# GAT and mixture-of-experts on 8 cores: `a` loaded as two rows and turned by one transpose, `W a` as one 130-column product, the spread of the GAT gamma and beta moved behind the second block's values, four more warming transposes

### What is the reference?

```python
# x: 128 graphs x 128 nodes x 128 features; adj: 128 x 128 x 128
def gnn(h, adj, W, a, gamma, beta):          # h = layernorm(x)
    Wh = h @ W
    s1, s2 = Wh @ a[:128, 0], Wh @ a[128:, 0]
    e = s1[:, :, None] + s2[:, None, :]
    e = where(adj > 0, where(e > 0, e, 0.2 * e), -9e15)
    h_prime = softmax(e, axis=2) @ Wh
    return gelu(layernorm(h_prime) * gamma + beta)
x = x + gnn(layernorm(x), adj, W, a, gamma, beta)
x = x + ffn(layernorm(x), ...)               # 8 experts, hidden 256, top 2 by a router
```

### Which lines change?

- `a` is loaded as two rows of 128 on two partitions, and one transpose turns it; before, it was one row of 256 on one partition, turned by two one-column products with the row of ones. The wait on the ones goes away with them.
- `W a` is one product over all 130 columns of `WT_a`, in place of its last two; ScalarE takes columns 128 and 129 of it.
- On TensorE `spread_gnn` moves from ahead of `values.0` to behind `values.1` and its warming words, just ahead of `scores.1`. On ScalarE its copy moves behind `values.1`.
- Two warming words stand where `spread_gnn` was, and two more behind `values.0`: 59 in all.

```diff
 PROGRAM = {
     "PE": """
         warm.0 ... warm.11 turn_W.0 warm.12
-        warm.13 warm.14 warm.15 W_a.0 node_scores.0 spread_gnn.0 values.0 warm.16 warm.17 warm.18 scores.0 warm.19
-        warm.20 warm.21 warm.22 warm.23 warm.24 node_scores.1 lift_W1.0 warm.25 warm.26 values.1 warm.27 warm.28
-        warm.29 warm.30 warm.31 scores.1 probT.0 warm.32 lift_W1.1 project.0 ...
+        warm.13 warm.14 warm.15 W_a.0 node_scores.0 warm.16 warm.17 values.0 warm.18 warm.19 warm.20 warm.21 warm.22
+        scores.0 warm.23 warm.24 warm.25 warm.26 warm.27 warm.28 node_scores.1 lift_W1.0 warm.29 warm.30 values.1
+        warm.31 warm.32 warm.33 warm.34 warm.35 spread_gnn.0 scores.1 probT.0 warm.36 lift_W1.1 project.0 ...
     "ACT": """
-        turn_W.0 node_scores.0 W_a.0 split_W1_hi.0 values.0 spread_gnn.0 split_W1_hi.1 node_scores.1 softmax.0
-        split_W1_lo.0 split_W1_hi.2 probT.0 split_W1_hi.3 values.1 split_W1_lo.1 softmax.1 affine.0 split_W1_lo.2
+        turn_W.0 node_scores.0 W_a.0 split_W1_hi.0 values.0 split_W1_hi.1 node_scores.1 softmax.0 split_W1_lo.0
+        split_W1_hi.2 probT.0 split_W1_hi.3 values.1 spread_gnn.0 split_W1_lo.1 softmax.1 affine.0 split_W1_lo.2
...
-        a_row = sb("a_row", [1, 2 * D])
+        a_rows = sb("a_rows", [2, D])
...
-            scalar.dma_start(a_row[:, :], gnn_a.rearrange("k o -> o k")).then_inc(a_loaded, 16)
+            scalar.dma_start(a_rows[:, :], gnn_a.rearrange("(r d) o -> r (d o)", r=2)).then_inc(a_loaded, 16)
...
                 if stage == "W_a":
                     scalar.wait_ge(Wa_product, 1)
-                    a.copy(Wa_cols, hid_bank[1][:, 256:258]).then_inc(Wa_ready, 1)
+                    a.copy(Wa_cols, hid_bank[1][:, 384:386]).then_inc(Wa_ready, 1)
...
                     pe.wait_ge(w_loaded, 16)
                     pe.wait_ge(a_loaded, 16)
-                    pe.wait_ge(ones_ready, 1)
                     t.transpose(hid_bank[1][:, 0:128], W_sb, ident[:, :])
-                    for r in range(2):
-                        ins = t.matmul(hid_bank[1][:, 128 + r:129 + r], a_row[:, r * D:(r + 1) * D], ones_row[:, 0:1],
-                                       start=True, stop=True)
-                    ins.then_inc(W_turned, 1)
+                    t.transpose(hid_bank[1][:, 128:130], a_rows[:, :], ident[0:2, 0:2]).then_inc(W_turned, 1)
                 if stage == "W_a":
                     pe.wait_ge(WT_copied, 1)
-                    t.matmul(hid_bank[1][:, 256:258], WT_a[:, 0:128], WT_a[:, 128:130], start=True, stop=True).then_inc(Wa_product, 1)
+                    t.matmul(hid_bank[1][:, 256:386], WT_a[:, 0:128], WT_a[:, :], start=True, stop=True).then_inc(Wa_product, 1)
```

More of the change, by code:

```diff
@@ L46 @@
         warm.0 warm.1 warm.2 warm.3 warm.4 warm.5 warm.6 warm.7 warm.8 warm.9 warm.10 warm.11 turn_W.0 warm.12
-        warm.13 warm.14 warm.15 W_a.0 node_scores.0 spread_gnn.0 values.0 warm.16 warm.17 warm.18 scores.0 warm.19
-        warm.20 warm.21 warm.22 warm.23 warm.24 node_scores.1 lift_W1.0 warm.25 warm.26 values.1 warm.27 warm.28
-        warm.29 warm.30 warm.31 scores.1 probT.0 warm.32 lift_W1.1 project.0 warm.33 warm.34 warm.35 warm.36 warm.37
-        warm.38 lift_W1.2 warm.39 warm.40 warm.41 turn_rows.0 warm.42 warm.43 warm.44 warm.45 probT.1 warm.46
@@ new lines @@
+        scores.0 warm.23 warm.24 warm.25 warm.26 warm.27 warm.28 node_scores.1 lift_W1.0 warm.29 warm.30 values.1
+        warm.31 warm.32 warm.33 warm.34 warm.35 spread_gnn.0 scores.1 probT.0 warm.36 lift_W1.1 project.0 warm.37
+        warm.38 warm.39 warm.40 warm.41 warm.42 lift_W1.2 warm.43 warm.44 warm.45 turn_rows.0 warm.46 warm.47
+        warm.48 warm.49 probT.1 warm.50 lift_W1.3 project.1 warm.51 warm.52 ffn_norm.0 warm.53 warm.54 warm.55
+        warm.56 warm.57 warm.58 logits.0 up.0.0 up.0.1 up.0.2 up.0.3 gatesT.0 down.0.0 up.0.4 bias_term.0 up.0.5
@@ new lines @@
+        down.0.1 down.0.2 up.0.6 down.0.3 up.0.7 scores.2 ffn_norm.1 down.0.4 down.0.5 logits.1 up.1.0 down.0.6
+        down.0.7 probT.2 up.1.1 gatesT.1 up.1.2 mix.2 bias_term.1 down.1.0 project.2 up.1.3 up.1.4 up.1.5 down.1.1
+        down.1.2 down.1.3 down.1.4 up.1.6 scores.3 up.1.7 ffn_norm.2 down.1.5 down.1.6 logits.2 down.1.7 probT.3
+        up.2.0 mix.3 up.2.1 gatesT.2 down.2.0 project.3 bias_term.2 up.2.2 up.2.3 down.2.1 up.2.4 down.2.2 up.2.5
+        up.2.6 scores.4 down.2.3 ffn_norm.3 down.2.4 up.2.7 logits.3 down.2.5 down.2.6 up.3.0 gatesT.3 down.2.7
@@ L61 @@
+        up.3.1 probT.4 bias_term.3 down.3.0 mix.4 up.3.2 project.4 up.3.3 down.3.1 down.3.2 up.3.4 up.3.5 up.3.6
+        up.3.7 ffn_norm.4 down.3.3 down.3.4 logits.4 up.4.0 down.3.5 up.4.1 down.3.6 down.3.7 up.4.2 gatesT.4
+        down.4.0 down.4.1 bias_term.4 up.4.3 up.4.4 down.4.2 down.4.3 up.4.5 down.4.4 up.4.6 up.4.7 down.4.5
+        down.4.6 down.4.7
     """,
     "ACT": """
-        turn_W.0 node_scores.0 W_a.0 split_W1_hi.0 values.0 spread_gnn.0 split_W1_hi.1 node_scores.1 softmax.0
```

### What does the profiler show before the change?

The page is one execution under the profiler, slowest core; times in us unless marked ns, Lnnn a source line. Parts: engine busy times, 40 slices in busy tenths (PEclk is TensorE's granted clock), DMA queues, the critical chain, the costliest instruction groups (busy, mean ns, idle before and its releaser), DMA issues.

```text
span 147.7 us, 3055 instructions; the slowest of 8 cores (142.9 to 147.7 us)
## 1 busy us (share of the span) xinstructions
PE 138.9 (94%) x990; PEld 127.4 (86%) x990; DVE 103.3 (70%) x457; ACT 81.8 (55%) x165; POOL 41.2 (28%) x74
## 2 busy tenths in 40 slices
PE   5957998899999999999999999999999999999991
PEld 5643875799998999998989899989998999999991
DVE  2327479889998998999599888927547247945333
ACT  3125694694796643797675689036359542233620
POOL 5220224649133454232653304200232202000000
PEclk9996999999999999999999999999999999999999
DMA  3856980000000100000010000001100000020001
GB/s 89 245 151 201 236 251 6 4 0 2 4 2 0 38 4 0 0 0 0 7 53 0 0 7 0 0 0 44 33 0 0 0 4 0 0 71 0 4 0 53
DMA packets 8917, 5.58 MB, mean 38 GB/s; under 512 B 947, under 2 KB 8390, under 8 KB 8902
## 3 DMA queue, kind: packets, MB, share of 16 engines
q1 hardware_dynamic: 8752, 5.33, 12.9%
q10 hardware_dynamic: 150, 0.07, 0.2%
HBM read 4.34 MB, written 1.05 MB: 37 GB/s over the span
## 4 chain that ended last, share of the span: by engine, by line
PE 82%; DVE 4%; ACT 3%; issue 1%; DVEq 0%; ACTq 0%
PE y_bank L795 38%; PE hid_bank L827 11%; PE hid_bank L828 10%; PE hid_bank L833 10%; PE bank_a L956 2%; PE bank_b L942 2%; PE bank_c L929 2%; PE bank_b L837 2%; PE bank_a L837 1%; PE bank_a L864 1%; DVE acc L577 1%; ACT L530 1%; ACT prob L510 1%; PE y_bank L837 1%; PE bank_a L970 1%
## 5 line engine op out<-in xcount | busy, mean ns | idle before, releaser
L795 PE MATMUL y_bank<-W_sb,hid 128*128 128x128 f32 x504 | 60.7, 275 | 0.0
L458 ACT ACTIVATE hid<-hid_bank,b_sb 128x384 f32<-128x384 f32 (+2 forms) x80 | 45.1, 602 | 27.8 <-PE hid_bank L833 25.7
L795 PEld LDWEIGHTS y_bank<-W_sb,hid 128*128 128x128 f32 x504 | 59.1, 192 | 0.8 <-issue 0.2
L577 DVE SCALAR_TENSOR_TENSOR acc<-y_bank,gate,acc 128x128 f32<-128x128 f32 x126 | 36.1, 344 | 13.9 <-PE y_bank L795 13.4
L827 PE MATMUL hid_bank<-xn_hi,W_lo 128*128 128x384 f32 (+2 forms) x80 | 30.4, 381 | 0.1
L828 PE MATMUL hid_bank<-xn_hi,W_hi 128*128 128x384 f32 (+2 forms) x80 | 27.9, 349 | 0.0
L833 PE MATMUL hid_bank<-xn_lo,W_hi 128*128 128x384 f32 (+2 forms) x80 | 27.1, 349 | 0.0
L827 PEld LDWEIGHTS hid_bank<-xn_hi,W_lo 128*128 128x128 f32 x80 | 15.2, 190 | 1.9 <-ACT hid L458 0.8
L833 PEld LDWEIGHTS hid_bank<-xn_lo,W_hi 128*128 128x128 f32 x80 | 14.9, 188 | 1.4
L828 PEld LDWEIGHTS hid_bank<-xn_hi,W_hi 128*128 128x128 f32 x80 | 15.1, 189 | 1.0
L844 PE MATMUL hid_bank<-ident 128*128 128x128 f32 x55 | 9.7, 312 | 1.6 <-POOL ident L343 1.6
(11 more groups left out here) (135 smaller groups left out, 175.6 us busy)
## 6 DMA issues: line engine op xcount, KB each, us to landing
W_sb<-L_ffn_W_dram SPq DMA_DIRECT2D x4, 256.0 KB, 7.7
x_in<-x_dram SPq DMA_DIRECT2D x2, 256.0 KB, 8.1
adj_in<-adj_dram SPq DMA_DIRECT2D x2, 256.0 KB, 6.9
out_dram<-acc SPq DMA_DIRECT2D x2, 256.0 KB, 2.5
x_in<-x_dram SPq DMA_DIRECT2D x2, 192.0 KB, 6.6
adj_in<-adj_dram SPq DMA_DIRECT2D x2, 192.0 KB, 5.9
out_dram<-acc SPq DMA_DIRECT2D x2, 192.0 KB, 2.1
x_in<-x_dram SPq DMA_DIRECT2D x1, 128.0 KB, 3.0
```

The lines of the kernel that those rows point to most:

```text
L458: a.activation(hid[e % NH][:, h, 0:tokens], hid_bank[m % NHB][:, 0:tokens], ACT.Gelu, bias=b1_sb[:, m:m + 1]).then_inc(act[m], 1)
L577: ins = v.scalar_tensor_tensor(acc[q][:, j, :], down_at(b, e, j), gate[q][:, j, e:e + 1], acc[q][:, j, :], ALU.mult, ALU.add)
L795: ins = t.matmul(down_at(b, e, j), hid[e % NH][:, h, cols], W2_sb[:, e * HH + h, :], start=(h == 0), stop=(h == HH - 1))
```

### What were the times without the change?

| | |
|---|---|
| time, median of 3 runs | 148.81 us (148.79 to 148.89) |
| time of the profiled execution | 149.74 us |
| span of its slowest core, core 0 | 147.7 us |
| spans of cores 0 to 7 | 147.7, 142.9, 146.9, 146.0, 146.0, 146.1, 144.6, 146.9 us |
| mean granted TensorE clock, cores 0 to 7 | 0.988, 1.000, 1.000, 0.999, 0.999, 1.000, 1.000, 1.000 |
| busy on core 0 | PE 94%, DVE 70%, ACT 55%, POOL 28% |

### What was predicted before the run?

The prediction took TensorE's fixed order and the loads to bound the first 20 us, chiefly a wait for gamma and beta. About 1.5 us less and 0.4 more made a net 1.0 us: 147.8 us, range 146.8 to 148.9.

### Faster or slower?

The edit saved 0.62% of the run time.

| | before | after |
|---|---|---|
| time, median | 148.80 us (148.63 to 148.89, 4 runs) | 147.95 us (147.88 to 148.09, 4 runs) |
| ratio, 95% interval | | 0.9938 (0.9922 to 0.9953) |
| span of the slowest core, profiled execution | 147.7 us (core 0), then 146.9 (cores 2 and 7) | 146.0 us (core 6) |
| span of the fastest core, profiled execution | 142.9 us | 143.7 us |

The kernel became 0.6% faster: the slowest core gained and the fastest one lost 0.8 us.

A forecast was written before the change was run, and what follows sets the result against it.

The forecast's parts named there:

- TensorE stands at the spread, waiting for gamma and beta: Before the first block's values, cores 4, 2, 3, 5 and 7 were said to wait for these loads; removal saves 1 to 2 us.
- the spread costs at most 0.69 us, likely 0.4: Ahead of the second block's scores, the moved product was said to lengthen TensorE's chain by at most 0.69 us, likely 0.4.
- 1 to 2 us less on the slow cores: At the first values, the removed wait was said to save 1 to 2 us, until the next load or ScalarE's casts limit.
- The turn of a and W a: In the opening, turning a was said to save about 0.4 us, hidden by x; the wider W a to cost 0.1.
- Core 0 as not typical: Core 0's granted clock of 0.52 and 0.63 over 4 us, absent from other cores, was taken as not typical of executions.
- the four words make falls rarer: Four more warming words on TensorE were said to make low granted clocks like core 0's rarer; no size given.

### Why the time was right and the reason wrong

**The time.** 147.8 us was predicted, with 146.8 to 148.9 us as the range; it was 147.95 us, 0.9938 (0.9922 to 0.9953) of 148.80 us. That the time was met is luck, since the step that gave nearly all of it did not happen.

**The main cause.** What limited the kernel before in its first 14 us was TensorE's clock on the slowest cores. In its profiled execution five of eight cores ran at 1.2 GHz from the start until 12.5 to 14.4 us: six warming transposes took 1.49 us there and 0.82 us on the other cores. The changed kernel has full pace on every core by 11 us, and the slowest core's span went from 146.9 us (leaving aside core 0, whose clock fell in that one execution) to 146.0 us. Of 200 spans of single cores of the kernel before 113 were above 146.1 us without a fall of the clock that counts, of 32 of the changed kernel none. Half-pace starts are shorter there, not gone: two of its cores were at half pace until 10 and 11 us. Which cores are hit differs from one execution to the next.

**The step that failed: "TensorE stands at the spread, waiting for gamma and beta".** It was read from counts: core 4 had done six matmuls fewer than core 0 by 8 us, and six is the spread (2) plus the first values (4). Two adjoining slices count a matmul across their border twice; from 4 to 8 us in one it is 17 against 22, and the five are the four values and one warming word, while both matmuls of the spread had started on core 4 by 7.9 us. And TensorE was 2.00 of 2.00 us busy there: with the same instructions in the same order, fewer of them in a full stretch are slower ones, not a wait. The timeline of such a core has the spread starting at 7.28 us right behind the transposes of 6.68, all at half pace. With only the order and the warming words changed, which takes the supposed wait away, the kernel took 148.93 us, 1.001 (0.996 to 1.005) of before, where that theory has 147.4. With the spread put back ahead of the first values in the changed kernel, but as a product over 128 rows in place of one, it took 147.81 us, although the same load was waited for in the same place; with one row it was 149.43 us.

**The clock.** A core reaches full pace at about 5 us or far later, in the same program. The Trainium skill, "TensorE: Matmul & The Clock Gate", Part 1, says that the throttled state is the default, that activity releases it, and that the monitor is free-running and doesn't start with the kernel. The traces agree: all eight cores of the kernel before run the same words, and three rise at about 5 us, five at 12.5 to 14.4. A TensorE without gaps is not at full pace for that: on core 2 of the kernel before it was busy for the whole of every 2 us window from 4 to 16 us, and the pace rose only past 14 us. What it is busy with counts. With the spread ahead of the first values, changing its rows from 1 to 128 at equal columns took long spans without a fall from 5 of 32 cores to 0 of 72 and the time from 149.43 to 147.81 us (1.003 and 0.990 of the kernel before, which ran beside each on its chip).

**No part that was tried does it alone.** The turn of a alone: 149.64 us. Order and words alone: 148.93 us. The changed kernel without its four words: 149.37 us; with the spread back: 149.43 us; with W a of two columns again: 148.85 us. None of their ratios to the kernel before is further from 1 than 0.4%, and each had long spans: 13, 8, 6 and 9 of 32, and 15 of 96. Each leaves a stretch in which TensorE idles or works on one row or on one or two columns; that this is what the slow cores have in common is our reading, shown for the one row alone. The slowest of eight cores sets the time, so the gain only shows when no core is left.

**The term "the spread costs at most 0.69 us, likely 0.4".** It is 0.62 us on the chain of the slowest core, nearer to the bound than to the guess, and all cores pay it: the fastest span is 143.7 us with the spread ahead of the second scores, 143.0 us with it put back.

**The term "1 to 2 us less on the slow cores".** It was a guess at the length of a wait that does not exist, and its size held by luck, for another reason: the words behind the first lift start at 14.54 us before and 12.84 us after on the slowest core, 1.70 us. Less 0.71 us behind it, it is 0.99 us, and the spans differ by 0.9.

**The turn of a and W a.** The turn's matmuls on the row of a went from 1.01 to 0.26 us, hidden behind x as predicted: on six of the eight cores of the changed kernel TensorE then waits 0.3 to 0.6 us for the first block's normalised x. The saving of 0.7 us was put at 0.4. The wider product takes 0.64 us at half pace against 0.43, the 0.1 of the prediction being right at full pace (0.39 against 0.31). The prediction priced both by their length alone. With the wider product left out the kernel took 148.85 us in place of 147.95, which points to a worth in the clock, and nothing shows one for the turn.

**Core 0 as not typical.** Right. Its granted clock of 0.52 and 0.63 was a fall, and 7 of 200 spans of the kernel before were long with a fall against 113 without one. That the four words make falls rarer was said too. Counting every span with a mean clock below 0.995, long or not, there were 29 in 200 before and none in 32 after the change, but 4 in 32 without the words and 10 in 32 with the order and the words alone. So falls became rarer, and the words do not do it by themselves.

**What stays open.** Runs of 4 executions draw 32 cores, so 0 of 32 does not say that the changed kernel never has a long core. How much of the gain each part of the change carries is open, as is whether the one-column turn of a hinders the clock at all, and if so by its few columns or by its one row. A kernel with the spread over 128 rows and further words against falls was not tried; by the four fastest executions of the one without them (147.25 to 147.37 us) we estimate 147.3 us.

### What carries over to other kernels?

Before a low count in a busy stretch is called a wait, take one group of instructions of a known shape and compare its length between cores and stretches: 1.49 us for six warming transposes in place of 0.82 is the clock. A product with one row of weights in an opening can help to hold TensorE at half its clock although it is never idle; filling its rows was worth more here than its own length (149.43 to 147.81 us, for a product of 0.69 us), and products of one or two columns are worth the same trial. When the time is the slowest of eight cores, judge by the spans of single cores over several executions, and test the parts together as well as alone, since each can look useless or harmful by itself.

### What did the runs show of the hardware?

- The granted clock in the profile can read 1.00 while TensorE is at half pace, as long as no fall is on record. Core 2 of the kernel before shows 1.00 from 4 to 14 us while six transposes take 1.49 us; in the kernel with only the order and the words changed the same 1.49 us stood beside 0.50. A mean clock of 1.000 over a span is no sign that the start was fast.
- A product with one row of weights and 256 columns keeps TensorE busy (1.22 us at half pace), and with it ahead of the first values 5 of 32 cores had long spans from a slow start; over 128 rows, with zeros as the data of 127 of them, 0 of 72 had.
- A core at 2.4 GHz can fall back in this opening: 29 of 200 spans of the kernel before have a mean clock below 0.995. In the kernel with only the order and the words changed, one was at full pace in its words at 5 us; with TensorE 1.32 of 2 us busy from 6 to 8 us, the granted clock was 0.93 there and 0.50 until past 14 us. "Trainium Kernel Development and Optimization", Performance Expectations, in the Trainium skill, calls matmul busy time a bad metric of how close a kernel is to roofline, because matmuls are pipelined. The traces agree on the metric, here by way of the clock: 2.00 of 2.00 us busy stood for 9 matmuls on one core and for 16 on another in the same stretch, 8 to 10 us, of the kernel before.
